# Graph attention: row sums from one weight tile that POOL adds up, all leaky steps first, two banks for the norm's transposes

### Which function is being tuned?

```python
emb = features @ W + b
s_node = emb @ a_src
t_node = emb @ a_dst
e = exp(leaky_relu(s_node[src] + t_node[dst], negative_slope=0.1))
row_sum = segment_sum(e, src, num_segments=N)
results = segment_sum(e[:, None] * emb[dst], src, num_segments=N)
return results / row_sum[:, None]
```

### What does the change do?

DVE does all ten leaky steps before the first `times_counts`. POOL adds the ten finished weight tiles into one tile, `colsum`, which takes the place of the row of scores `srow`. The row sums of all ten output tiles are then ten products of `colsum` with ones, between the first and the second half of `ysum`, with a single reciprocal for all. PE signals `ps` per output tile after its `ysum` products; the transposes of the norm use two PSUM banks in turn instead of one and are placed differently between the products of the second half.

```diff
-        rsum = pe_ps
         ln_ps = env.banks(ctx, "gln", 1)
         wide = pe_ps + ln_ps
-        ln = Layernorm(env, ctx, 1, ln_ps)
+        ln = Layernorm(env, ctx, 1, ln_ps + pe_ps[1:])
+        rsum = pe_ps[0]
+        colsum = srow
...
                 counts.scatter(pool, CUT, CH)
+                for j in range(1, T):
+                    pool.wait_ge(g["at"], j + 1)
+                    if j > 1:
+                        pool.wait_ge(g["colsum"], j - 1)
+                    pool.tensor_tensor(colsum, AT[:, 0, :] if j == 1 else colsum, AT[:, j, :], ALU.add).then_inc(g["colsum"], 1)
...
-                leaky(0)
                 for j in range(T):
-                    if j + 1 < T:
-                        leaky(j + 1)
+                    leaky(j)
+                for j in range(T):
                     times_counts(j)
+                dve.wait_ge(g["rs_ps"], 1)
+                dve.reciprocal(rec[:, :], rsum[0:P, 0:2 * T:2]).then_inc(g["rec"], 1)
+                dve.wait_ge(g["rec"], 1)
                 for t in range(T):
                     dve.wait_ge(g["ps"], t + 1)
-                    dve.reciprocal(rec[:, t:t + 1], rsum[t % 2][0:P, 0:1]).then_inc(g["rec"], 1)
-                    dve.wait_ge(g["rec"], t + 1)
...
                     for t in range(YB):
-                        pe.matmul(ysum[t][0:P, :], AT[:, j, sl(t)], emb[:, j, :], start=(j == 0), stop=(j == T - 1))
-                for t in range(T):
-                    if t >= 2:
-                        pe.wait_ge(g["x"], t - 1)
-                    if t >= YB:
-                        pe.wait_ge(g["x"], t - YB + 1)
-                        for j in range(T):
-                            pe.matmul(ysum[t % YB][0:P, :], AT[:, j, sl(t)], emb[:, j, :], start=(j == 0), stop=(j == T - 1))
+                        last = pe.matmul(ysum[t][0:P, :], AT[:, j, sl(t)], emb[:, j, :], start=(j == 0), stop=(j == T - 1))
+                        if j == T - 1:
+                            last.then_inc(g["ps"], 1)
+                pe.wait_ge(g["colsum"], T - 1)
+                for t in range(T):
+                    last = pe.matmul(rsum[0:P, 2 * t:2 * t + 2], colsum[:, sl(t)], env.ones[0:P, 0:2], start=True, stop=True)
+                last.then_inc(g["rs_ps"], 1)
+                flipped = 0
+                for t in range(YB, T):
+                    pe.wait_ge(g["x"], t - YB + 1)
                     for j in range(T):
-                        last = pe.matmul(rsum[t % 2][0:P, 0:2], AT[:, j, sl(t)], env.ones[0:P, 0:2], start=(j == 0), stop=(j == T - 1))
+                        last = pe.matmul(ysum[t % YB][0:P, :], AT[:, j, sl(t)], emb[:, j, :], start=(j == 0), stop=(j == T - 1))
                     last.then_inc(g["ps"], 1)
-                    if t >= 2:
-                        ln.flip(pe, t - 2)
-                ln.flip(pe, T - 2)
-                ln.flip(pe, T - 1)
+                    while flipped < min(2 * (t - YB) + 1, t):
+                        ln.flip(pe, flipped)
+                        flipped += 1
+                for t in range(flipped, T):
+                    ln.flip(pe, t)
```

More of the change, by code:

```diff
@@ L623, in graph_attention @@
     g = {n: env.sem("gat_" + n) for n in ("weights", "emb_ps", "emb", "s", "t", "diag", "s_ps", "s_row", "cnt0", "cnt1", "head",
-                                          "iota", "node", "pick", "head_ps", "z", "leak2", "exp", "num", "at", "ps", "rec", "x")}
+                                          "iota", "node", "pick", "head_ps", "colsum", "rs_ps", "z", "leak2", "exp", "num", "at", "ps", "rec", "x")}
     YB = T // 2
```

### What did one profiled run look like?

The page is one execution under the profiler, slowest core; times in us unless marked ns, Lnnn a source line. Parts: engine busy times, 40 slices in busy tenths (PEclk is TensorE's granted clock), DMA queues, the critical chain, the costliest instruction groups (busy, mean ns, idle before and its releaser), DMA issues. The chain is left out here.

```text
span 2767.5 us, 39491 instructions
## 1 busy us (share of the span) xinstructions
PE 2482.8 (90%) x10702; PEld 1552.9 (56%) x10702; DVE 1863.2 (67%) x4311; ACT 1382.5 (50%) x3812; POOL 1081.0 (39%) x868
## 2 busy tenths in 40 slices
PE   3995899999879999999971999999999989959869
PEld 2562466844346666666641666666666646634453
DVE  5571741451468898899867899999999943324582
ACT  1110210110348888888861889889899831001310
POOL 3877300000046666666620566666666610000000
PEclk9987987989889999999985999999999999879888
DMA  7220121003045555555530555444444420020001
GB/s 253 76 63 1 39 60 69 4 30 90 12 125 160 161 160 160 161 161 160 160 86 21 133 110 112 98 98 95 94 97 97 95 66 1 0 74 0 1 0 37
DMA packets 272617, 236.72 MB, mean 86 GB/s; under 512 B 170439, under 2 KB 214298, under 8 KB 272463
## 3 DMA queue, kind: packets, MB, share of 16 engines
q0 software_dynamic: 157760, 135.99, 19.2%
q1 hardware_dynamic: 112719, 93.43, 13.8%
q10 hardware_dynamic: 2063, 6.40, 0.7%
HBM read 214.47 MB, written 62.17 MB: 100 GB/s over the span
## 5 line engine op out<-in xcount | busy, mean ns | idle before, releaser
L1530 PE MATMUL pey<-W2Ev,erT 128*125 128x512 f16 x2040 | 468.4, 379 | 0.0
L1530 PE MATMUL pey<-W2Ek,erT 128*125 128x512 f16 x2040 | 468.3, 379 | 0.0
L1316 POOL DMA_INDIRECT hg<-hidden_k,srci x170 | 221.7, 1304 | 535.3 <-POOLq L1128 481.4
L1530 PEld LDWEIGHTS pey<-W2Ek,erT 128*125 128x125 f16 x2040 | 272.7, 136 | 136.4 <-issue 0.2
L1530 PEld LDWEIGHTS pey<-W2Ev,erT 128*125 128x125 f16 x2040 | 272.2, 136 | 136.2 <-DVE erT L1356 0.2
L1316 POOL DMA_INDIRECT hg<-hidden_v,srci x170 | 208.8, 1228 | 319.7 <-DVE ehs L1345 224.0
L1345 DVE TENSOR_TENSOR ehs<-peh,hg 125x512 f32<-125x512 f32 x340 | 235.2, 692 | 99.9 <-PE peh L1512 86.9
L1459 ACT ACTIVATE esq<-ehs 125x512 f32<-125x512 f32 x340 | 214.2, 630 | 133.8 <-DVE ehs L1345 133.7
L1323 POOL DMA_INDIRECT eqg<-queries,dsti x170 | 206.0, 1212 | 148.3 <-DVE logits L1388 147.1
L1329 POOL DMA_INDIRECT aggregate<-etot,scati x170 | 231.6, 1362 | 69.1 <-issue 49.8
L1470 ACT ACTIVATE er<-pet,edge_bev,edge_gv 128x125 f32<-128x125 f32 x680 | 251.6, 449 | 0.2 <-issue 0.2
(11 more groups left out here) (362 smaller groups left out, 4231.2 us busy)
## 6 DMA issues: line engine op xcount, KB each, us to landing
ef<-in_edge_attr SPq DMA_DIRECT2D x340, 64.0 KB, 3.9
shared<-edge_keys SPq DMA_DIRECT2D x17, 625.0 KB, 4.2
edr<-in_dst SPq DMA_DIRECT2D x170, 61.0 KB
counts<-shared ACTq DMA_DIRECT2D x1, 3750.0 KB, 23.9
aggregate<-shared SPq DMA_DIRECT2D x1, 2937.0 KB, 14.0
shared<-counts SPq DMA_DIRECT2D x10, 273.4 KB
counts<-cnum,cidx POOLq DMA_INDIRECT x170, 2.6
hg<-hidden_k,srci POOLq DMA_INDIRECT x170, 5.7
```

The costliest lines, as they stand in the source:

```text
L1316: g.indirect_dma_start(out=hg[:, u, :], out_offset=None, in_=tab[mode][:, :], in_offset=bass.IndirectOffsetOnAxis(ap=env.srci[:, c:c + 1], ...
L1530: last = pe.matmul(py[u % 2][0:P, :], rT[:, u, r, sl(k)], W2[:, w2, k, :], start=(k == 0 and r == w2), stop=(k == KC - 1 and r == 1))
```

### How fast was the old version?

| | us |
|---|---|
| median of 3 runs | 2765.81 |
| lowest, highest | 2765.17, 2766.78 |
| the profiled execution's own time | 2769.18 |
| span of its profile | 2767.5 |
| PE busy in the span | 2482.8 (90%) |
| DVE busy | 1863.2 (67%) |
| ACT busy | 1382.5 (50%) |
| POOL busy | 1081.0 (39%) |

### What was predicted before the run?

ACT's pace was to bound the weight-making, then PE the ten rounds, row sums and second half, DVE hidden; +20 - 16 - 11 - 2 - 1 = -10 us gave 2755.5 us, range 2750 to 2761.

### What happened to the run time?

New time over old: 0.9969, so close to no change.

The changed kernel takes 2757.67 us (median of 9 runs, 2755.65 to 2761.05) against 2766.91 us (median of 9 runs, 2765.17 to 2767.92) for the kernel before: 9.2 us less, a ratio of 0.9969 with a 95% interval of 0.9959 to 0.9979. The profiled execution took 2757.26 us, its span is 2755.5 us. Over the span PE's busy time fell from 2482.8 to 2455.8 us, and POOL's rose from 1081.0 to 1102.0 us.

What follows compares the result with a forecast made beforehand.

Steps and rivals of the forecast that it cites:

- ten leaky steps at ACT's pace: Before ysum: times_counts(0) waits for all ten leaky steps, so the first ysum product starts about 19 us later.
- a lower clock after PE's idle time: Start of the ten rounds: PE's first products after idling may find a lower clock, another 1 us.
- The row sums ahead of the second half: Between ysum's halves: ten products, one reciprocal and one update of X remain, about 3.5 us; 16 us less.
- 11 us of row sums: Second half of ysum: the five outputs lose 2.24 us of row sums each, 11 us less.
- 2 us of clock: Second half: products after long row sums took 11.05 us, later ones 8.75; a steadier clock returns some 2 us.
- 1 us at the end: End of the stage: two banks for the transposes save under 1 us.
- The strongest way to the slower side: POOL's adds: at 7.5 us each the chain ends near 414, not 395; PE waits, kernel 2774 us; slower 0.05.
- the estimate: POOL's nine adds: each takes two to three times DVE's 1.46 us, off the path, with about 49 us available.

### Why was the prediction right?

The 9.2 us are the difference of two larger effects, each measured by itself. Taking the row sums from one tile, with the second half of ysum and its transposes in their new order, made the kernel 29.4 us faster when the leaky steps were left in their old place (2738.19 us against 2767.55 us). This is the main cause of the gain: PE is the limit there, and its products for the row sums fell from 28.7 to 2.2 us. Putting the ten leaky steps ahead of the counts made the kernel before 19.9 us slower when it was changed alone (2787.48 us), since PE sat idle for 23.62 us while ACT paced them. The sum, 9.4 us faster, is what the change as a whole gave (2757.67 us against 2766.91 us). The two parts hardly depend on each other: taken from the other side, the row sums gave 29.8 us with the leaky steps first (2787.48 to 2757.67), and the leaky steps cost 19.5 us in the changed kernel (2738.19 to 2757.67).

The prediction was 2755.5 us with 2750 to 2761 as its range, from +20 - 16 - 11 - 2 - 1 = -10 us. Its mechanism and its two large terms held; two small ones came out by another way than it said. "First half" and "second half" are PE's ysum products for output tiles 0 to 4 and 5 to 9, a "group" is the products for one output tile of the second half. The first half has ten rounds, one for each weight tile; the stage runs from PE's first products for the counts (`heads`) to the last copy of the norm's transposes.

- The first ysum product was to wait for ten leaky steps at ACT's pace, and so to come about 19 us later. This held. From PE's first `heads` to that product it took 27.03 us instead of 7.87. ACT starts a round every 2.37 us, PE sat idle for 23.62 us, and the ten rounds of the first half were not faster for DVE's lighter load (52.27 us with the leaky steps first alone, 52.20 us before), since PE was their limit in both.
- Another 1 us was to come from a lower clock after PE's idle time. The ten rounds of the changed kernel took 52.90 us instead of 52.20, and the first ten records 5.86 us instead of 5.16. That the longer idle time did this is not shown. After the same 23.62 us of idle time these records took 5.23 us with the leaky steps first alone and 5.58 us in the changed kernel with one bank; after only 4.46 us they took 5.16 us before and 6.26 us with the leaky steps put back. That the term came out near is luck.
- The row sums ahead of the second half were to save 16 us; from the first row sum to the second half it took 3.34 us instead of 19.67, 16.3 us less.
- The second half was to save 11 us of row sums, 2 us of clock and 1 us at the end, 14 in all; it saved 15.2 us (67.64 to 52.44). The row sums of its five groups, each 2.10 us from their start to the next transposes, are 10.5 us of that. The clock was the term that was mis-sized: the 100 records of ysum's second half took 49.4 us before and 45.5 us after, 3.9 us less. The reason given for it held only partly: the group behind the row sums, which was to recover, still took 10.54 us (11.05 before). What came back lay elsewhere. Before, the third and the fifth group took 10.45 us each, at a granted clock of 0.83, each with row sums of two columns just ahead of it (so had the second and fourth, which ran at full clock). With those gone, groups two to five take 8.75 us each, at a granted clock of 1.00, the full 2.4 GHz. What pulls the clock down stays open. Row sums just ahead do not settle it: with the same 2.24 us of them and the same pause of 1.10 us in front, the first group took 10.54 us at a granted clock of 0.84 in the changed kernel, and 8.85 us at 1.00 with the leaky steps put back.
- The second bank was put at under 1 us. What is left of the 15.2 us for the transposes, their new places and two banks together, is 0.8 us. Within the changed order the bank itself is worth more: with one bank instead of two the stage took 139.17 us instead of 135.71, 3.5 us more. The whole kernel took 2760.33 us against 2757.67, but the intervals of the two overlap. The changed code puts transposes in pairs between the products, and with one bank PE waits 0.77 us inside each pair for ACT's copy; the prediction had not looked at this.
- The strongest way to the slower side was a POOL add of 7.5 us, and the estimate was two to three times DVE's time. POOL took 2.4 to 2.8 us, 1.6 to 1.9 times DVE's 1.46 us, and the sum was ready 2.3 us before PE asked for it. The Trainium skill, on the page GPSIMD Engine Reference, section 3.1 (Elementwise — side-by-side cycle accounting), has a two-input f32 add of 2048 elements at 4497 ns on GpSimd, 1.96 times DVE's; scaled to 1250 elements that is an estimate of 2.74 us, which lies inside the 2.40 to 2.82 us of this trace.

By the stage alone the change saved 11.7 us, by the medians 9.2, and the forecast of 10 lies between them. The two profiled executions differ by 12.0 us as a whole, because the one before took 2.3 us more than the median of its kernel and the one after 0.4 us less. Outside the stage, where the code does not differ, the five profiled executions vary by 2.7 us ahead of it (314.0 to 316.7 us) and by 4.2 us behind it (2301.6 to 2305.8 us). So an agreement to within 1 us says little about the small terms.

### What carries over to other kernels?

When a change brings several parts, price each by the stretch it acts in: here one part cost 19.9 us and another gave 29.4, and the kernel with the costly part left out, which needs only a tile of its own for the sum, takes 2738.19 us. Doing all of one step ahead of the next makes everything behind it wait for the slowest producer: here the next engine, PE, was the limit afterwards and sat idle for 23.62 us. A product with very few columns is not cheap in proportion. Ten products with two columns took 2.24 us, ten with 512 columns 8.75 us, and in the kernel before the row sums kept PE busy for 28.7 us while their weight loads took 29.5 us. Here it paid to let POOL, which had no other work there, add up the tiles first, so that ten such products were left of a hundred.

### What did the runs show of the hardware that was not expected?

A POOL add that started just after a DVE step with two inputs in SBUF was held up by about as long as that step still ran. With the leaky steps back between the counts, DVE's step ran from 340.18 to 341.63 us and POOL's add, started at 340.34, took 3.55 us; the last add, with no DVE step beside it, took 2.40 us. The difference, 1.15 us, is close to the 1.29 us that the DVE step had left. It was so in each of the seven rounds with a leaky step beside the add. From the second on, POOL's adds alternate between two durations, for a reason that no run shows: 3.55 and 4.00 us in these rounds, 2.40 and 2.83 us in the last two, which have no leaky step, and 2.40 and 2.82 us in the changed kernel. So the delay is 1.15 to 1.17 us in both. The mean of eight adds rose from 2609 to 3483 ns, while DVE's leaky steps stayed at 1.45 us (1460 and 1452 ns) and its product with the counts went from 1461 to 1470 ns. The Trainium skill, on the page SBUF — State Buffer, section SBUF: two separate sides, says that GpSimd and a DVE operation with two SBUF inputs take turns at a shared pair of ports, the second to start being blocked until the first is done; where POOL came second the trace agrees, with these 1.15 us. Where DVE came second, started at 338.76 with 0.18 us of a POOL add still to run, its step took 1.50 us instead of 1.46, a delay shorter than that overlap.
